# Inverse roots of three norms: logarithm and exponential on ScalarE in place of a bit trick and three Newton rounds on VectorE

**Profile.** How to read it: one execution, slowest core, us unless ns; L and a number is a source line. 1 busy time by engine, 2 the same in 40 slices (tenths; PEclk the granted TensorE clock), 3 DMA queues, 4 the chain that set the end, 5 groups by cost and what they waited for, 6 DMA issues and landing times.

```text
span 168.3 us, 4149 instructions
## 1 busy us (share of the span) xinstructions
PE 151.6 (90%) x1662; PEld 109.3 (65%) x1662; DVE 91.8 (55%) x258; ACT 91.7 (54%) x195; POOL 81.4 (48%) x83
## 2 busy tenths in 40 slices
PE   7999988985799999988898989999999999999950
PEld 3546656544455468676563536889999999999930
DVE  2570595766134525744229398787556555547451
ACT  3002477458837149658572445758766666566520
POOL 3920001966774008863753024799896535345300
PEclk9999999999999999999999999999999999999997
DMA  5999500079877900666302910000000000000001
GB/s 146 282 255 360 219 4 0 0 236 360 328 287 264 393 4 0 206 280 190 122 4 63 430 80 0 4 2 4 4 0 4 6 0 4 0 4 0 4 2 53
DMA packets 5959, 19.36 MB, mean 115 GB/s; under 512 B 465, under 2 KB 1841, under 8 KB 5426
## 3 DMA queue, kind: packets, MB, share of 16 engines
q1 hardware_dynamic: 5938, 19.08, 32.8%
HBM read 18.88 MB, written 0.20 MB: 113 GB/s over the span
## 4 chain that ended last, share of the span: by engine, by line
PE 69%; DVE 13%; ACT 7%; DMA 3%; issue 3%; POOL 3%; DVEq 0%; POOLq 0%; ACTq 0%
PE PS L767 11%; PE PS L1008 10%; PE PS L1043 9%; PE PS L1012 7%; PE PS L760 4%; PE PS L761 4%; ACT early L395 3%; DMA staged<-in_gateup 3%; PE PS L832 3%; PE PS L906 3%; PE PS L977 2%; PE PS L891 2%; PE PS L754 2%; POOL wgu_sb L293 2%; PE PS L1053 2%
## 5 line engine op out<-in xcount | busy, mean ns | idle before, releaser
L293 POOL TENSOR_TENSOR wgu_sb<-staged,wgu_sb 128x432 f16<-128x432 f32 (+6 forms) x21 | 35.2, 1698 | 24.5 <-ACT wgu_sb L339 14.8
L767 PE MATMUL PS<-neg 128*128 128x512 f16 x153 | 38.0, 393 | 1.2 <-POOL neg L269 1.0
L301 POOL TENSOR_TENSOR wdh<-wd_sb,wdh 120x384 f16<-120x384 f32 (+11 forms) x26 | 21.9, 843 | 15.9 <-ACT wdh L424 13.2
L767 PEld LDWEIGHTS PS<-neg 128*128 128x128 f16 x153 | 15.0, 101 | 17.1 <-issue 2.7
L1043 PE MATMUL PS<-wdh,sel 122*128 122x192 f16 (+7 forms) x180 | 20.5, 247 | 0.6 <-DVE sel L679 0.5
L679 DVE TENSOR_TENSOR sel<-PS,sel 122x256 f16<-122x256 f32 (+13 forms) x33 | 13.2, 399 | 13.2 <-ACT sel L435 13.2
L1008 PE MATMUL PS<-early,wgu_sb 128*120 128x128 f16 (+6 forms) x282 | 20.3, 220 | 0.0
L339 ACT CAST wgu_sb<-staged 128x432 f16<-128x432 f32 (+6 forms) x21 | 17.4, 867 | 2.6 <-DMA staged<-in_gateup 2.5
L1008 PEld LDWEIGHTS PS<-early,wgu_sb 128*120 128x120 f16 (+6 forms) x282 | 18.4, 128 | 0.4
L451 ACT ACTIVATE early<-PS 122x256 f32<-122x256 f32 (+13 forms) x33 | 12.1, 366 | 10.4 <-PE PS L1014 10.2
L712 DVE TENSOR_TENSOR PS<-early,PS 122x256 f32<-122x256 f32 (+13 forms) x33 | 13.2, 402 | 8.1 <-ACT early L451 8.1
(11 more groups left out here) (167 smaller groups left out, 268.5 us busy)
## 6 DMA issues: line engine op xcount, KB each, us to landing
staged<-in_gateup SPq DMA_DIRECT2D x1, 1980.0 KB, 7.6
wd_sb<-in_down SPq DMA_DIRECT2D x1, 1920.0 KB, 12.9
staged<-in_gateup SPq DMA_DIRECT2D x1, 1633.5 KB, 6.7
wd_sb<-in_down SPq DMA_DIRECT2D x1, 1536.0 KB, 9.3
staged<-in_gateup SPq DMA_DIRECT2D x1, 1344.0 KB, 7.1
staged<-in_gateup SPq DMA_DIRECT2D x1, 1281.0 KB, 5.9
shared<-in_down SPq DMA_DIRECT2D x1, 1248.0 KB, 8.1
staged<-in_gateup SPq DMA_DIRECT2D x1, 1134.0 KB, 6.1
```

Of the source, the lines that this page charges most:

```text
L293: g.tensor_tensor(wgateup[e][1][:, m, c0:c1], staged_piece(p)[:, m, :], wgateup[e][0][:, m, c0:c1], ALU.subtract).then_inc(sem("lower"), 1)
L301: g.tensor_tensor(wd_half[1][0:w, u % NDOWN, 0:nc_, :], wdown[e][:, j:j + nc_, :], wd_half[0][0:w, u % NDOWN, 0:nc_, :], ALU.subtract).the ...
L767: mm(PS[:, bank, :], neg1[:], neg1[:].unsqueeze(1).broadcast_to([P, 4, P]), start=True, stop=True)
```

**Timings so far.**

- time, median of 3: 170.05 us (169.91 to 170.17)
- profiled execution: time, span: 170.13 us, 168.3 us
- granted TensorE clock, mean: 0.995
- busy: TensorE, VectorE, ScalarE, GpSimd: 151.6, 91.8, 91.7, 81.4 us
- the chain that ended last: TensorE 69%, VectorE 13%, ScalarE 7%
- loads of a table set on ScalarE: two, 1.28 us each: at 0.73 us and at 95.89 us
- filler products of `keep_warm`: 153, of 393 ns, 38.0 us busy; 10.9% of that chain

**Reference program.**

```python
def _gn(v, G=32, eps=1e-05):          # mean and variance over all tokens of a group of 6 channels
    ...
    return ((g - m) / jnp.sqrt(s + eps)).reshape(v.shape)

def _ln_t(v, eps=1e-05):              # over the 192 channels of each token
    ...
    return (v - m) / jnp.sqrt(s + eps)

x = x + _L0_conv_ref(_gn(x), ...)     # 12 heads, relative positions by row and column, softmax
t = _to_tokens(x)                     # 256 tokens x 192 channels
t = t + _L1_attn_ref(_ln_t(t), ...)   # 12 heads, causal
t = t + _L1_ffn_ref(_ln_t(t), ...)    # 8 experts, the best 2 of each token, silu(g) * u @ down
```

**Modification.** The integer start value and the three Newton rounds are taken out of VectorE. ScalarE computes ln(variance + 1e-5) and exp(-0.5 of it), and VectorE does one Newton round of three operations. ScalarE's table set is loaded by hand at the start, one that holds both functions, and the set for silu ahead of the experts, where a small silu stood. In the two layer norms ScalarE's root stands between the second and the third piece of its weight rounding. The filler after the sums of squares goes from 18 to 10 products, and after each attention's projection from 20 to 13.

```diff
--- before.py
+++ after.py
@@ -338,6 +338,18 @@
                 act.wait_ge(sem(f"gateup{p}_in"), 16)
                 a.copy(wgateup[e][0][:, m, c0:c1], staged_piece(p)[:, m, :]).then_inc(sem("upper"), 1)
 
+            def root(log, y, variance):
+
+                a.activation(log, variance, ACT.Ln, bias=1e-5).then_inc(sem("log"), 1)
+                roots[0] += 1
+                act.wait_ge(sem("log"), roots[0])
+                a.activation(y, log, ACT.Exp, scale=-0.5).then_inc(sem("root"), 1)
+
+            roots = [0]
+            a.preload_act_table_set("natural_log_exp_and_others")
+            act.wait_ge(sem("variance"), 1)
+            root(gst[:, 0, :], gst[:, 3, :], gst[:, 2, :])
+
             for l in range(2):
                 L = f"L{l}_"
 
@@ -401,14 +413,19 @@
                 a.copy(OT[0:HALF, :, :], PS[0:HALF, 2, :].rearrange("p (c n) -> p c n", c=2)).then_inc(sem(L + "OT"), 1)
                 if l == 1:
                     act.wait_ge(sem("L1_PV"), NB)
-                for p, m in (((4, 0), (4, 1), (4, 2)), ((6, 2), (7, 0), (7, 1), (7, 2)))[l]:
+                places = (((4, 0), (4, 1), (4, 2)), ((6, 2), (7, 0), (7, 1), (7, 2)))[l]
+                for p, m in places[0:2]:
+                    upper(p, m)
+                act.wait_ge(sem(f"variance{l + 1}"), TC)
+                root(lrt[:, 1, :], lrs[:], lmv[:, :, 1])
+                for p, m in places[2:]:
                     upper(p, m)
             act.wait_ge(sem("L2_xT_ps"), 1)
             a.copy(xT[0:HALF, :, :], PS[0:HALF, 2, :].rearrange("p (c n) -> p c n", c=2)).then_inc(sem("L2_xT"), 1)
             act.wait_ge(sem("logit_shift"), 1)
             a.activation(rg[:, 1], rg[:, 0], ACT.Exp).then_inc(sem("logit_exp"), 1)
 
-            a.activation(lrt[:, 1, :], lrt[:, 0, :], ACT.Silu)
+            a.preload_act_table_set("silu_and_others")
             act.wait_ge(sem("L2_xn"), TC)
             for c0, at in ((0, 0), (P, 2 * P), (P, 2 * P + 2 * REST)):
                 n = P if c0 == 0 else REST
@@ -478,24 +495,21 @@
                 ins.then_inc(sem("dve_chain"), 1)
                 dve.wait_ge(sem("dve_chain"), done[0])
 
-            def inverse_root(y, a, t):
-
-                link(v.tensor_scalar(y.bitcast(I32), a.bitcast(I32), 1, None, ALU.logical_shift_right))
-                link(v.tensor_scalar(y.bitcast(I32), y.bitcast(I32), -1.0, float(0x5F3759DF), ALU.mult, ALU.add))
-                for _ in range(3):
-                    link(v.tensor_tensor(t, y, y, ALU.mult))
-                    link(v.scalar_tensor_tensor(t, t, -0.5, a, ALU.mult, ALU.mult))
-                    link(v.scalar_tensor_tensor(y, t, 1.5, y, ALU.add, ALU.mult))
-
-            def inverse_root_rows(y, a, less, t):
-
-                link(v.tensor_scalar(y.bitcast(I32), a.bitcast(I32), 1, None, ALU.logical_shift_right))
-                link(v.tensor_scalar(y.bitcast(I32), y.bitcast(I32), -1.0, float(0x5F3759DF), ALU.mult, ALU.add))
-                for _ in range(3):
-                    for i in range(TC):
-                        ins = v.scalar_tensor_tensor(t[:, i:i + 1], y[:, i:i + 1], y[:, i:i + 1], less[:, i:i + 1], ALU.mult, ALU.mult)
-                    link(ins)
-                    link(v.scalar_tensor_tensor(y, t, 1.5, y, ALU.add, ALU.mult))
+            def inverse_root(y, variance, less, t):
+
+                v.tensor_scalar(less, variance, 1e-5, -0.5, ALU.add, ALU.mult)
+                dve.wait_ge(sem("root"), 1)
+                link(v.tensor_tensor(t, y, y, ALU.mult))
+                link(v.tensor_tensor(t, t, less, ALU.mult))
+                link(v.scalar_tensor_tensor(y, t, 1.5, y, ALU.add, ALU.mult))
+
+            def inverse_root_rows(n, y, variance, less, t):
+
+                link(v.tensor_scalar(less, variance, 1e-5, -0.5, ALU.add, ALU.mult))
+                dve.wait_ge(sem("root"), n)
+                link(v.tensor_tensor(t, y, y, ALU.mult))
+                link(v.tensor_tensor(t, t, less, ALU.mult))
+                link(v.scalar_tensor_tensor(y, t, 1.5, y, ALU.add, ALU.mult))
 
             def group_norm():
                 xg = xs[:].rearrange("p t (g c) -> p t g c", g=GROUPS)
@@ -508,11 +522,12 @@
                 link(ins)
                 v.tensor_tensor(sq[:], xn[:], xn[:], ALU.mult).then_inc(sem("gn_sq"), 1)
                 dve.wait_ge(sem("gn_sqsum"), 1)
-                link(v.tensor_reduce(gst[:, 2, :], PS[:, 1, 0:DIM].rearrange("p (g c) -> p g c", g=GROUPS), AX.X, ALU.add))
-                link(v.tensor_scalar(gst[:, 3, :], gst[:, 2, :], 1e-5, None, ALU.add))
-                inverse_root(gst[:, 2, :], gst[:, 3, :], gst[:, 0, :])
+                v.tensor_reduce(gst[:, 2, :], PS[:, 1, 0:DIM].rearrange("p (g c) -> p g c", g=GROUPS), AX.X, ALU.add
+                                ).then_inc(sem("variance"), 1)
+                dve.wait_ge(sem("variance"), 1)
+                inverse_root(gst[:, 3, :], gst[:, 2, :], gst[:, 1, :], gst[:, 0, :])
                 for t in range(TC):
-                    v.tensor_tensor(xc[:, t], xc[:, t], gst[:, 2, :].unsqueeze(2).broadcast_to([P, GROUPS, GC]),
+                    v.tensor_tensor(xc[:, t], xc[:, t], gst[:, 3, :].unsqueeze(2).broadcast_to([P, GROUPS, GC]),
                                     ALU.mult).then_inc(sem("L0_xn"), 1)
 
             def layer_norm(src, l):
@@ -520,11 +535,9 @@
                     ins = v.bn_stats(lst[:, t, :], src[:, t, :])
                 link(ins)
                 for t in range(TC):
-                    ins = v.bn_aggr(lmv[:, t, :], lst[:, t, :])
-                link(ins)
-                v.tensor_scalar(lst[:, 0, 0:TC], lmv[:, :, 1], 1e-5, -0.5, ALU.add, ALU.mult)
-                link(v.tensor_scalar(lrt[:, 0, :], lmv[:, :, 1], 1e-5, None, ALU.add))
-                inverse_root_rows(lrs[:], lrt[:, 0, :], lst[:, 0, 0:TC], lrt[:, 1, :])
+                    v.bn_aggr(lmv[:, t, :], lst[:, t, :]).then_inc(sem(f"variance{l}"), 1)
+                dve.wait_ge(sem(f"variance{l}"), TC)
+                inverse_root_rows(l + 1, lrs[:], lmv[:, :, 1], lrt[:, 0, :], lrt[:, 1, :])
                 for t in range(TC):
                     v.tensor_scalar(xn[:, t, :], src[:, t, :], lmv[:, t, 0:1], lrs[:, t:t + 1],
                                     ALU.subtract, ALU.mult).then_inc(sem(f"L{l}_xn"), 1)
@@ -779,7 +792,7 @@
             for t in range(TC):
                 ins = mm(PS[:, 1, 0:DIM], ones[:], sq[:, t, :], start=(t == 0), stop=(t == TC - 1))
             ins.then_inc(sem("gn_sqsum"), 1)
-            keep_warm(7, 18)
+            keep_warm(7, 10)
             pe.wait_ge(sem("cst_in"), 16)
 
             for l in range(2):
@@ -937,7 +950,7 @@
                     ins = over_channels(PS[:, 3, t * DIM:(t + 1) * DIM], lambda c, k: OT[0:k, c, t * P:(t + 1) * P],
                                         lambda c, k: wproj[l][0:k, c, :])
                 ins.then_inc(sem(L + "proj_ps"), 1)
-                keep_warm(7, 20)
+                keep_warm(7, 13)
 
 
             transpose_tokens(xn, 2, sem("L2_xn"), sem("L2_xT_ps"))
```

**Effect.** Change in run time: -2.6%.

The changed kernel took 166.02 us (median of four, 165.60 to 166.36) against 170.11 us: a ratio of 0.974, 95% interval 0.968 to 0.980. Ratios with intervals compare undisturbed executions only, so they can differ a little from the quotient of two medians. The profiled execution took 166.36 us, with a mean granted clock of 0.990.

A forecast was written before the change was run, and what follows sets the result against it. VectorE's string of small dependent operations was taken to bound the kernel at the three norms. Savings of 1.5, 1.3 and 1.6 us, together 4.4 us, gave 165.7 us, range 164.9 to 166.7 us.

The forecast's parts named there:

- What binds at the norms: At the three norms everything waits for VectorE's small dependent operations; GpSimd's work and weight loads shift along, keeping nearly all gain.
- The group norm: Variance to scaling there: 2.77 us becomes 1.25 us, two activations 0.52 us plus three VectorE links 0.68 us; saving 1.5 us.
- The forecast's new strings: Predicted times from variance to scaling after the change: 1.25 us group norm, 1.15 us first, about 1.45 us second layer norm.
- its price of an activation: A small ScalarE activation between two VectorE operations costs about 0.26 us from hand to hand; two give about 0.52 us.
- The first layer norm: Aggregation to scaling there: 2.43 us becomes 1.15 us, with three VectorE links of about 0.20 us; saving 1.3 us.
- The second layer norm: Root there: 3.06 us becomes about 1.45 us, the scaled variance still waiting for GpSimd until 89.84 us; saving 1.6 us.
- The filler: TensorE's filler at the norms, eight and seven products of 0.216 us fewer, ends before the activations come; no saving counted.
- ScalarE's weight rounding: ScalarE's conversions around the roots are done or have slack: two fewer ahead of the variance, others end before its next copy.
- The rival to the forecast: Two table loads of 1.28 us at each root would add 7.7 us, about 173.3 us; chance of slower 0.03.
- The sum: Savings at the three norms of 1.5, 1.3 and 1.6 us, together 4.4 us, giving 165.7 us.

The follow-up runs named there:

- the one with one wait fewer: The changed kernel with the layer norms' scaled variance no longer waited for by itself, so the Newton round's first operation waits only for the root: 166.11 us, ratio 0.972.

**Why the prediction was right, and where a term of it was off.**

The main cause is the shorter string of dependent steps between each variance and the scaling by its root. In the trace of the changed kernel it fell from 2.77 to 1.23 us in the group norm, from 2.43 to 1.56 us in the first layer norm and from 3.06 to 1.42 us in the second, 4.05 us together; the last sum into the output began 4.34 us earlier, and the time went from 170.11 to 166.02 us. That it is the number of steps, and not that ScalarE does them, shows in the old kernel with the short filler and one Newton round in place of three: 166.73 us against 170.47 us, with nothing moved to ScalarE and strings of 1.37, 1.26 and 1.9 us.

- **What binds at the norms.** The prediction said that VectorE's string is what everything waits for, and that weight rounding and loads shift with it. They did: the gain stood in the chain at 1.7 us after the first norm, 2.7 us after the second and 4.3 us after the third, and none was given back.
- **The group norm**, forecast as 1.5 us, gave 1.54 us. Each handover between the engines took 0.03 us; the two activations with their handovers took 0.55 us (forecast 0.52 us), the three operations of the Newton round 0.68 us, as forecast. The forecast's new strings are each 0.03 to 0.05 us longer than the terms it names for them (1.25 us for 0.52 and 0.68 us), and the handover in its price of an activation stood in no row beside it; neither moves the result by more than 0.15 us.
- **The first layer norm**, forecast as 1.3 us, gave 0.87 us. This is the term that was mis-sized. It counted two activations at 0.26 us from hand to hand and missed that VectorE's next operation waits for two semaphores, the root and its own scaled variance. One of them stands as an instruction of the sequencer; it ended at 52.80 us and the operation began at 53.27 us. From the end of that wait to the operation it took 0.48 us in three traces of kernels with it. When the scaled variance was made on ScalarE and one wait was left, the operation began 0.02 us after the root, and with that done in both layer norms the kernel took 165.34 us against 165.77 us for the changed kernel beside it. What the 0.48 us is spent on, no run shows. The Trainium skill, Perfetto Trace Analysis, Identifying Dependency Chains, says that an instruction that waits for several engines may have such a wait instruction put ahead of it; the traces agree, with a wait of 0.02 us standing alone ahead of the operation.
- **The second layer norm**, forecast as 1.6 us, gave 1.64 us, for the reason given: VectorE's scaled variance is held while GpSimd subtracts a piece of weights. It took 0.80 us and ended with that piece. By the Trainium skill, SBUF — State Buffer, Who interferes with whom, a VectorE instruction with two SBUF inputs contends with a GpSimd instruction that reads SBUF. The trace agrees: with the scaled variance moved to ScalarE, the Newton round's first product took 0.32 us in place of 0.16 us and ended 0.01 us after GpSimd's piece.
- **The filler.** The prediction gave the shorter filler no price and no gain, since it ends before the activations come. That holds for the pair of changes only. With the short filler alone the kernel took 171.55 to 175.55 us against 170.12 to 171.46 us, a ratio of 1.011 (1.004 to 1.017): in its longest execution, the one profiled, TensorE stood idle 2.55 us at the first layer norm, and its granted clock fell to its lower level of 1.2 GHz (0.58 over the next four microseconds). In the kernel after, the idle times at the layer norms are 1.04 and 0.90 us and the granted clock in the norms stays at 1.00. With the long filler and the new roots the kernel took 167.93 us, since in the group norm eighteen products held transposes until 12.04 us whose input was there at 10.6 us. So about 2.5 us of the gain comes from the roots alone (170.47 to 167.93 us) and about 2 us from filler that could be cut because of them. The Trainium skill, TensorE: Matmul & The Clock Gate, What's actually happening, has this as a clock whose default is throttled and which activity releases; the idle 2.55 us and the 0.58 behind it agree.
- **ScalarE's weight rounding.** The prediction said that it has slack around the roots. It had: ScalarE was idle for 1.51 and 1.19 us ahead of the two layer norms' variances, and the pieces left behind the roots (one at the first, two at the second) ended at 53.57 and 88.41 us, ahead of the next copies at 55.27 and 89.20 us.
- **The tables.** The rival to the forecast, two table loads at each root, did not come about: the changed kernel has two loads of 1.28 us in all, one ahead of the first norm and one ahead of the experts, as before. The Trainium skill, ScalarE: Activation LUTs, Table sets: the hidden batching unit, says that one set holds both logarithm and exponential; the two loads agree.
- **The sum.** 4.4 us were forecast and 4.1 us measured, 165.7 against 166.02 us; the first layer norm's 0.4 us of missing gain covers the difference.

**What to carry to other kernels.**

Between a statistic and its use count the dependent steps, not the engines: each small one costs about 0.2 us here, and a move to another engine adds 0.03 us where the receiver waits for one semaphore, but 0.5 us where it waits for two and the one that stands apart comes last. Let independent helper values be made by the engine whose semaphore is waited for anyway. Ask too whether all the steps are needed: two Newton rounds fewer, with the start value kept on VectorE, came within 1 us of the whole change. Filler that keeps TensorE's clock must be cut to the new length of the wait when the wait gets shorter, and not before: too long it holds real work, too short it costs the clock.

**What was not expected of the hardware.**

- A wait that stands as an instruction of its own took 0.02 us, but the VectorE operation behind it began 0.48 us later. It showed in each of the three traces in which this wait was met last (52.80 to 53.27 us, 52.93 to 53.41 us, and 54.39 to 54.87 us with the long filler); where another delay was longer, as in the second layer norm (wait ended at 86.87, operation at 87.20 us, right behind the held scaled variance), the 0.48 us did not show.
- An operation of two elements per partition on VectorE took 0.17 us alone, and 0.80 or 1.08 us while GpSimd was in a long subtraction, until that ended. Which layer norm's first operation it hits depends on when a piece of weights has landed, and that moved between executions: in the first layer norm GpSimd's piece ended 0.34 us before the end of the aggregation in the profiled kernel after, and 1.1 us behind it in the one with one wait fewer.
- With the old roots and the short filler TensorE stood idle for 2.55 and 2.53 us at the layer norms and lost the higher clock both times: it was granted 0.50 from 58 to 61 us and from 96 to 102 us. Idle times of 1.04 and 0.90 us in the kernel after, and of 1.78 us at the group norm of the kernel that lost it, left it at 1.00. The length of one idle time does not tell all: with one Newton round the clock was 0.61 from 40 to 44 us, in the first attention, where no wait of TensorE from 36 us on was longer than 1.35 us and the other profiled kernels kept 1.00.
